# A dense pass over node rows in ten small steps a unit, with four accumulator banks in place of eight

**Trace summary.** The page is one execution under the profiler, slowest core; times in us unless marked ns, Lnnn a source line. Parts: engine busy times, 40 slices in busy tenths (PEclk is TensorE's granted clock), DMA queues, the critical chain, the costliest instruction groups (busy, mean ns, idle before and its releaser), DMA issues. The chain is left out here.

```text
span 4437.5 us, 54781 instructions
## 1 busy us (share of the span) xinstructions
PE 2908.7 (66%) x13218; PEld 2095.1 (47%) x13218; DVE 2588.8 (58%) x7447; ACT 1853.7 (42%) x4985; POOL 2531.6 (57%) x2608
## 2 busy tenths in 40 slices
PE   3555547888888888856566547875453333994695
PEld 2333324666666666634333324553443332984453
DVE  5555545666666666657666656885444664005884
ACT  0000005555555555536555553332443554331485
POOL 5777753444444444414355547885776875772376
PEclk9777777888887888868777768897666565675555
DMA  3444432222222222226545554332554554551342
GB/s 98 111 113 108 114 93 70 84 85 85 83 84 81 83 86 83 84 68 185 148 113 156 159 149 117 107 109 79 154 162 128 158 150 123 156 162 40 114 150 76
DMA packets 748530, 500.12 MB, mean 113 GB/s; under 512 B 52376, under 2 KB 705665, under 8 KB 748228
## 3 DMA queue, kind: packets, MB, share of 16 engines
q1 hardware_dynamic: 689926, 435.12, 33.8%
q0 software_dynamic: 51200, 49.58, 4.9%
q10 hardware_dynamic: 7200, 13.14, 1.0%
HBM read 330.24 MB, written 210.09 MB: 122 GB/s over the span
## 5 line engine op out<-in xcount | busy, mean ns | idle before, releaser
L1141 POOL TENSOR_TENSOR dense_u<-dense_x,c_b_p 125x1024 f32<-125x1024 f32 x100 | 235.0, 2350 | 695.5 <-DMA dense_x<-in_x 695.5
L1234 PE MATMUL dense_psO<-row_out,dense_x1T 128*125 128x130 f32 x1600 | 377.9, 324 | 16.2 <-DVE dense_out L1345 12.2
L1996 PE MATMUL conv_psA<-c_L_gnn_W,conv_agg 128*128 128x128 f32 x800 | 186.9, 428 | 301.9 <-DVE conv_agg L2044 301.9
L1235 PE MATMUL dense_psO<-hidden_out,dense_hT 128*125 128x130 f32 x1600 | 363.9, 315 | 0.0
L1234 PEld LDWEIGHTS dense_psO<-row_out,dense_x1T 128*125 128x125 f32 x1600 | 308.8, 233 | 99.7 <-issue 97.2
L366 DVE TENSOR_SCALAR h_hot_w<-h_row_nof,h_partsf 128x1024 bf16<-128x1024 int16 x400 | 175.4, 492 | 256.8 <-PE h_ps L412 256.4
L1996 PEld LDWEIGHTS conv_psA<-c_L_gnn_W,conv_agg 128*128 128x128 f32 x800 | 173.6, 329 | 315.7 <-DVE conv_agg L2044 315.7
L1372 POOL DMA_INDIRECT found<-node_table,src_ix x200 | 289.7, 1449 | 53.5 <-issue 46.8
L2443 POOL DMA_INDIRECT out<-b_out,out_ix x200 | 199.4, 997 | 184.3 <-ACT b_out L2432 124.0
L1235 PEld LDWEIGHTS dense_psO<-hidden_out,dense_hT 128*125 128x125 f32 x1600 | 296.8, 230 | 0.0
L557 POOL DMA_INDIRECT l_src<-d,found x200 | 248.1, 1241 | 70.5 <-issue 54.9
(11 more groups left out here) (376 smaller groups left out, 8108.4 us busy)
## 6 DMA issues: line engine op xcount, KB each, us to landing
dense_x<-in_x SPq DMA_DIRECT2D x100, 500.0 KB
out<-dense_out SPq DMA_DIRECT2D x100, 500.0 KB
s<-chain_s_x SPq DMA_DIRECT2D x75, 512.0 KB, 4.5
b_x<-d SPq DMA_DIRECT2D x100, 256.0 KB, 3.0
h_dst<-in_dst_ext ACTq DMA_DIRECT2D x50, 256.5 KB
s<-h_rows SPq DMA_DIRECT2D x50, 256.0 KB
d<-h_rows SPq DMA_DIRECT2D x50, 256.0 KB
b_src<-s SPq DMA_DIRECT2D x50, 256.0 KB
```

What stands on the lines that cost most here:

```text
L1141: pool.tensor_tensor(self.u[:, b], self.x[:, b], self.k.c["b_p"][0:self.P, 0:D].unsqueeze(1).to_broadcast([self.P, UT, D]), ALU.add).then_ ...
L1234: pe.matmul(self.tile(b, t), self.x1T[:, b, h, at:at + P], self.k.row_out[:], start=(t == lo), stop=False, skip_group_check=True)
L1235: last = pe.matmul(self.tile(b, t), self.hT[:, b, h, at:at + P], self.k.hidden_out[:], start=False, stop=(t == hi - 1), skip_group_check=True)
L1996: last = pe.matmul(psA[j][:, at], agg[:, j, at], c[weight][:], start=True, stop=True, skip_group_check=True)
```

**Timings so far.**

- time, median of 3 (lowest, highest): 4414.64 us (4397.06, 4426.2)
- the profiled execution, its span: 4439.24 us, 4437.5 us
- busy over the span: PE, DVE, ACT, POOL: 66%, 58%, 42%, 57%
- 720 to 1920 us: PE, DVE, ACT, POOL busy: 1037.35, 754.29, 683.24, 506.18 us
- 720 to 1920 us: granted clock, DMA share: 0.82, 0.26
- granted clock at 1202 to 1206 us: 1.00
- granted clock at 1206 to 1208, 1208 to 1210 us: 0.81, 0.50

**Reference program.**

```python
x = _layernorm(x + relu(agg0 @ Wp.T + bp + x))                       # no edge: agg0 = 0
x = _layernorm(x + relu(((1 + eps) * x + neigh) @ W1 + b1) @ W2 + b2) # no edge: neigh = 0
x = _layernorm(x + h2(x))   # h = relu(agg @ W + b) + h, twice; no edge: a constant row
x = _layernorm(x + elu(agg3 + bias))                                 # no edge: a constant row
```

**Modification.**

- A unit is now a sequence of steps at fixed offsets. A unit starts every 10 steps, and its last step, the store, is at 28, so three are in flight. The engines' lists are one loop over steps each.
- There are two banks for turned rows and the hidden product (`psT`, one for each half), and two for z (`psZ`). z no longer stays in its bank: ScalarE copies each group to SBUF, squares it from there, and later multiplies each of the 8 row tiles by the gain. The product with `mix` starts a fresh bank, and VectorE adds it to the scaled z, which is stored.
- `mixer` now holds the factors of the two constant rows with the last norm in them. `u` and `out` are gone, and `t`, `x1`, `square`, `x1T`, `hT`, `stats` and `mixT` have one buffer.
- GpSimd issues one gather of `found` for every six steps, as before two for a unit. Nothing of the dense pass moves to another stage.

Old methods, shown above, are left out of the diff.

```diff
@@ -114,11 +114,15 @@
...
             sb(n, [D, 1]) for n in ("first_bias", "second_bias", "conv_bias", "elu_bias", "pair_twice"))
-        k.mix = sb("mix", [2 * UT, UT * (D + 2)])
+        k.mix = sb("mix", [2 * UT, UT * D])
         prepare_weights(k)
         dense_constants(k)
+        lasting = {n: nc.alloc_semaphore(f"dense_{n}") for n in DenseRows.SINGLE}
+        lasting.update({n: [nc.alloc_semaphore(f"dense_{n}{b}") for b in (0, 1)] for n in DenseRows.PAIRED})
         graph_and_scores(k)
-        dense_pass(k)
+        with ExitStack() as inner:
+            k.dense = DenseRows(k, lasting, inner, "dense", args["x"], k.out)
+            dense_pass(k)
         softmax0(k)
         attention0_sum(k)
         chain_pass(k, "chain_s", D, k.tiles, k.s[0], None)
...
+            wide = k.mix[:].rearrange("p (t f) -> p t f", f=D)
             for t in range(UT):
-                dve.tensor_scalar(wide[:, t, 0:D], rows[0:2 * UT, 0], c["identity"][0:2 * UT, 2 * t:2 * t + 1], 0.5, ALU.mult, ALU.mult).then_inc(s["block"], 1)
-            dve.tensor_scalar(rows[:, 2], rows[:, 1], 0.5, None, ALU.mult).then_inc(s["spread"], 1)
-            dve.wait_ge(s["block"], 1 + UT)
-            dve.wait_ge(s["spread"], 1)
+                dve.tensor_scalar(wide[:, t], rows[0:2 * UT, 0], c["identity"][0:2 * UT, 2 * t:2 * t + 1], None, ALU.mult).then_inc(s["block"], 1)
+            dve.wait_ge(s["block"], UT)
             for t in range(UT):
-                dve.scalar_tensor_tensor(wide[:, t, 0:D], rows[0:2 * UT, 2], c["identity"][0:2 * UT, 2 * t + 1:2 * t + 2], wide[:, t, 0:D], ALU.mult, ALU.add)
+                dve.scalar_tensor_tensor(wide[:, t], rows[0:2 * UT, 1], c["identity"][0:2 * UT, 2 * t + 1:2 * t + 2], wide[:, t], ALU.mult, ALU.add)
             dve.wait_ge(s["columns_ready"], 1)
             dve.tensor_scalar(k.row_out[:, D:D + 1], ps[0][:, 0:1], 4.0 / D, None, ALU.mult)
             dve.tensor_scalar(k.row_out[:, D + 1:D + 2], ps[1][:, 0:1], 4.0 / D, None, ALU.mult)
...
@@ -1081,338 +1081,301 @@
...
-              "x1T_kept", "hidden_ready", "hT_ready", "z_ready", "square_ready", "dots_kept", "size_ready", "sdz_ready", "rz_ready",
-              "gap2_ready", "variance2", "sd2_ready", "r2_ready", "mix_ready", "mixT_ready", "mixT_kept", "dot3_ready", "gap3_ready",
-              "variance3", "sd3_ready", "r3_ready", "rr_ready", "gain_ready", "full_ready", "out_ready"]
+              "x1T_kept", "hidden_ready", "hT_ready", "z_ready", "z_kept", "square_ready", "size_ready", "sdz_ready", "rz_ready",
+              "gap2_ready", "variance2", "sd2_ready", "r2_ready", "dot3_ready", "gap3_ready", "variance3", "sd3_ready", "r3_ready", "rr_ready",
+              "gain_ready", "scaled_ready", "mixT_ready", "mixT_kept", "rest_ready", "out_ready"]
     PAIRED = ["loaded", "stored_out"]
+    PARTS = 10
+    GROUPS = ((0, 3), (3, 6), (6, 8))
 
     def __init__(self, k, s, ctx, tag, source, final):
         self.k, self.s, self.source, self.final = k, s, source, final
         self.units = k.n_nodes // (UT * DENSE_P)
+        self.parts = self.PARTS * self.units + 32
+        self.at = {"sync": -14, "gpsimd": -14, "vector": -14, "scalar": -14, "tensor": -14}
         P = self.P = DENSE_P
+        half = self.half = UT // 2 * P
 
...
-        self.stats = sb("stats", [P, 2, UT, 6])
-        self.x1T, self.hT = sb("x1T", [D, 2, 2, UT // 2 * P]), sb("hT", [D, 2, 2, UT // 2 * P])
-        self.small = {n: sb(n, [P, 2, UT]) for n in ("diff", "gap", "both", "var1", "sd1", "r1", "size", "rz", "gap2", "var2", "sd2", "r2",
-                                                     "dot3", "gap3", "var3", "sd3", "r3", "rr", "gain")}
-        self.dots, self.mixer = sb("dots", [P, 2, UT, 2]), sb("mixer", [P, 2, UT, 2])
-        self.mixT = sb("mixT", [2 * UT, 2, P])
-        self.psT = [ctx.enter_context(k.nc.psum_tensor(f"{tag}_psT{b}", [D, CH], F32)) for b in (0, 1)]
-        self.psO = [[ctx.enter_context(k.nc.psum_tensor(f"{tag}_psO{b}{n}", [D, CH], F32)) for n in range(3)] for b in (0, 1)]
-
-    GROUPS = ((0, 3), (3, 6), (6, 8))
-
...
+    def unit(self, n, offset):
+
+        u, rest = divmod(n - offset, self.PARTS)
+        return u if rest == 0 and 0 <= u < self.units else None
 
...
+    def group(self, bank, n, width):
+
+    def sync(self, sp, count):
+        s = self.s
+        for n in range(self.at["sync"], min(self.at["sync"] + count, self.parts)):
+            u = self.unit(n, -14)
+            if u is not None:
+                if u > 1:
+                    sp.wait_ge(s["t_ready"], u - 1)
+                sp.dma_start(self.x[:, u % 2], self.rows_of(self.source, u)).then_inc(s["loaded"][u % 2], 16)
+            u = self.unit(n, 28)
+            if u is not None:
+                sp.wait_ge(s["out_ready"], 3 * u + 3)
+                sp.dma_start(self.rows_of(self.final, u), self.z[:, u % 2, :, 0:D]).then_inc(s["stored_out"][u % 2], 16)
+        self.at["sync"] += count
+
...
+    def gpsimd(self, pool, count):
+        s = self.s
+        for n in range(self.at["gpsimd"], min(self.at["gpsimd"] + count, self.parts)):
+            u = self.unit(n, 0)
+            if u is not None:
+                pool.wait_ge(s["loaded"][u % 2], 16 * (u // 2 + 1))
+                if u > 0:
+                    pool.wait_ge(s["x1_ready"], u)
+                pool.tensor_tensor(self.t[:], self.x[:, u % 2], self.k.c["b_p"][0:self.P, 0:D].unsqueeze(1).to_broadcast([self.P, UT, D]),
+                                   ALU.add).then_inc(s["bias_added"], 1)
+        self.at["gpsimd"] += count
+
+    def vector(self, dve, count):
+        s, m, P = self.s, self.small, self.P
+        for n in range(self.at["vector"], min(self.at["vector"] + count, self.parts)):
+            u = self.unit(n, 20)
+            if u is not None:
+                b = u % 2
+                dve.wait_ge(s["sd3_ready"], u + 1)
+                if u > 1:
+                    dve.wait_ge(s["mixT_ready"], u - 1)
+                dve.reciprocal(self.mixer[:, b, :, 1], m["sd3"][:, b]).then_inc(s["r3_ready"], 1)
+                dve.wait_ge(s["r3_ready"], u + 1)
+                dve.tensor_tensor(self.mixer[:, b, :, 0], m["r2"][:, b], self.mixer[:, b, :, 1], ALU.mult).then_inc(s["rr_ready"], 1)
+                dve.wait_ge(s["rr_ready"], u + 1)
+                dve.scalar_tensor_tensor(m["gain"][:, b], self.mixer[:, b, :, 0], 2.0, m["rz"][:, b], ALU.mult, ALU.mult).then_inc(s["gain_ready"], 1)
+            u = self.unit(n, 1)
+            if u is not None:
+                dve.wait_ge(s["bias_added"], u + 1)
+                dve.scalar_tensor_tensor(self.t[:], self.t[:], 0.0, self.x[:, u % 2], ALU.max, ALU.add).then_inc(s["t_ready"], 1)
+                dve.wait_ge(s["t_ready"], u + 1)
+                for t in range(UT):
+                    last = dve.bn_stats(self.stats[:, t], self.t[:, t])
+                last.then_inc(s["stats_ready"], 1)
+            u = self.unit(n, 2)
+            if u is not None:
+                b = u % 2
+                dve.wait_ge(s["stats_ready"], u + 1)
+                dve.tensor_tensor(m["diff"][:, b], self.stats[:, :, 1], self.stats[:, :, 4], ALU.subtract)
+                dve.tensor_tensor(m["both"][:, b], self.stats[:, :, 2], self.stats[:, :, 5], ALU.add).then_inc(s["joined"], 1)
+                dve.wait_ge(s["joined"], u + 1)
+                dve.tensor_tensor(m["gap"][:, b], m["diff"][:, b], m["diff"][:, b], ALU.mult).then_inc(s["squared_gap"], 1)
+                dve.wait_ge(s["squared_gap"], u + 1)
+                dve.scalar_tensor_tensor(m["var1"][:, b], m["both"][:, b], 1.0 / 32, m["gap"][:, b], ALU.mult, ALU.add).then_inc(s["variance1"], 1)
+            u = self.unit(n, 22)
+            if u is not None:
+                dve.wait_ge(s["mixT_ready"], u + 1)
+                if u > 0:
+                    dve.wait_ge(s["rest_ready"], 3 * u)
+                dve.tensor_copy(self.mixT[:], self.psT[0][0:2 * UT, 0:P]).then_inc(s["mixT_kept"], 1)
+            u = self.unit(n, 4)
+            if u is not None:
+                b = u % 2
+                dve.wait_ge(s["sd1_ready"], u + 1)
+                dve.reciprocal(m["r1"][:, b], m["sd1"][:, b]).then_inc(s["r1_ready"], 1)
+            u = self.unit(n, 14)
+            if u is not None:
+                dve.wait_ge(s["square_ready"], u + 1)
+                dve.tensor_reduce(m["size"][:, u % 2], self.square[:], mybir.AxisListType.X, ALU.add).then_inc(s["size_ready"], 1)
+            for g, (lo, hi) in enumerate(self.GROUPS):
+                u = self.unit(n, 24 + g)
+                if u is not None:
+                    b = u % 2
+                    dve.wait_ge(s["scaled_ready"], u + 1)
+                    dve.wait_ge(s["rest_ready"], 3 * u + g + 1)
+                    dve.tensor_tensor(self.z[:, b, lo:hi, 0:D], self.z[:, b, lo:hi, 0:D], self.group((g + 1) % 2, g, D), ALU.add).then_inc(s["out_ready"], 1)
+            u = self.unit(n, 16)
+            if u is not None:
+                b = u % 2
```

(189 more changed lines are left out.)

197 lines of the change are left out of this document (14 added, 183 removed).

**Estimate beforehand.** The prediction took the ScalarE–TensorE hand-over in the dense pass as the bound: 4415 us plus 220 for the longer turn plus 100 for the lower clock is 4735. It predicted 4730 us, 4590 to 4880 in 8 cases of 10.

**After the run.** Slower: a run takes 10.2% more time than it did.

The changed kernel takes 4860.19 us, median of 4 runs (4851.6 to 4869.92), against 4411.59 us for the kernel before in the same comparison (4397.06 to 4426.2). The ratio is 1.1017, 95% interval 1.0975 to 1.106: 449 us slower. The time lies inside the predicted range, 130 us above the likeliest value.

A forecast was written before the change was run, and what follows sets the result against it.

The forecast's parts named there:

- the hand-over between ScalarE and TensorE: Dense pass: this sets the turn, 12.4 us a unit, though TensorE looks like the limit at 86% busy.
- about 11 us of work a unit: Dense pass: ScalarE's own work after the change, with z scaled and evacuated there; its waits do not vanish.
- the added work: ScalarE in the dense pass: eight z scalings (2.43 us for x1 rows) and three z copies, about 0.47, 0.47, 0.37 us.
- The ring at the full clock: ScalarE's fixed order through one dense-pass turn: 14.6 us a unit against 12.4, adding 220 us over 100 units.
- the clock's term: TensorE in the dense pass: idling lowers the granted clock, stretching its work by 1 us a unit, 100 us in all.
- a single gap: Dense pass before the change: TensorE idle time right before the granted clock stood at 0.50, from 1208 to 1210 us.
- a partial stretch of 4 us of work: TensorE's 4 us in the dense-pass chain should stretch by a further 1 us a unit at the lower clock.
- The way to the other side: Dense pass: other units' work fills ScalarE's waits, near 11 us a unit, about 4290 us; faster by over 1% given 0.08.

**Why the prediction was right, and where it was too low.**

**The main cause.** The change puts the passing of one unit between ScalarE and TensorE into a single ring without slack, in which TensorE pauses several times a turn and does the turning and both hidden products at the low clock. In the kernel before, squares, size and roots belong to a unit one or two turns older than the one being turned, and TensorE runs z products of the older unit while ScalarE works. In the changed kernel ScalarE's list takes a unit's z at once: keep, square, wait for the size, take the root, and only then scale the next unit's x1. A turn of the profiled executions grew from 12.37 to 16.79 us, 437 us over 99 turns, and the kernel became 449 us slower. Two parts of the ring were taken out with all work done and with the changed kernel's own banks and buffers. Moving the scaling of z by one step, into ScalarE's wait for z products, took 0.90 us off the turn (4783.61 us for 4860.19), some 0.2 us of it where TensorE sets the pace, at a mean clock of 0.79 for 0.74. Four unused matmuls a unit in TensorE's idle places, into a bank of their own, raised the granted clock from 0.74 to 0.99 and took off 1.61 us (4712.57 us). Both took off 2.49 us (4622.29 us), where the change had added 4.41. The 1.61 us is what the low clock costs in the changed kernel. It need not all have been added by the change, since the kernel before stood at 0.82 and not at 0.99, and unused matmuls were not tried in it. The remaining 1.9 us were not taken out by any run. In the trace of the kernel with both edits they stand beside waits of ScalarE such as 1.36 us for the size. How much of them belongs to the list's order and how much to the fewer buffers that call for this order stays open.

**That TensorE, at 86% busy, was not the limit, and the hand-over between ScalarE and TensorE was: right.** After the change TensorE is 71% busy, ScalarE 64%, and the turn is longer. Walking through ScalarE's list was the method that worked.

**That ScalarE gets about 11 us of work a unit: right, and it is not the cause.** ScalarE is busy 128.39 of 200 us, 10.8 us in a turn of 16.8. With seven of the eight new scalings left out, 2.1 us of work, the turn fell by 0.85 us alone (4785.17 us). The kernel before with eight copies a unit more, put where ScalarE waits for the hidden product, took 4385.6 us for 4411.12 us. The prediction began its case with the added work. What counted was where in the list it stood.

**The ring at the full clock, 14.6 us: about right.** The prediction followed ScalarE's list through one turn and added up its items. Scale x1 2.4, scale z 2.4, square 1.06 for the estimated 1.0, reduction 1.17 for 1.3 and wait 1.75 for the first z products for the 1.7 forecast came about as said. With the unused matmuls, at a clock of 0.99, the turn was 15.17 us. From the second relu to the end of the x1 scaling it took 10.65 us in the mean of 60 turns, where the forecast has 10.5. From there to the end of the second relu it took 4.49 us for 4.1. In that stretch ScalarE waits 0.81 us a turn for a small VectorE operation that is held up (74.8 us in 92 turns), a term the forecast didn't have.

**The step that failed is the size of the clock's term.** The prediction added 1 us a unit for a clock that falls after idle time. In most turns of the changed kernel the clock is 0.50 through all of the turning and both hidden products. The products then took 3.70 us, and 1.94 us with the clock at 0.99. Turning took 1.93 us, and 1.07 us with it. In one such turn the stretch from the end of the x1 scaling to the end of the second relu took 6.3 us (1510.37 to 1516.71 us), and with the unused matmuls it took 4.3 us (1512.94 to 1517.28 us). In the mean of 60 turns of each trace it took 6.15 and 4.49 us. The forecast had 4.1 us for it and 1 us for the clock. So the clock cost 1.7 us a unit in the mean, 2.0 us in a turn with all of it at 0.50, and not 1 us. The missing 0.7 us is, over 100 units, about 70 of the 130 us between 4730 and 4860. The 0.4 us that the stretch takes beyond 4.1 us even at the high clock is another 40. The prediction had noted 0.50 behind a single gap and priced a partial stretch of 4 us of work, although the ring gave TensorE several pauses in a row: 71% busy at a mean clock of 0.75, against 86% at 0.84 before.

The Trainium skill, "TensorE: Matmul & The Clock Gate", section "What's actually happening", says that only two levels are granted, 1.2 and 2.4 GHz. By that, the trace agrees: the stretches of the turn shown stand at 0.50 or 1.00, and the 0.78 is a stretch that holds the fall.

**The way to the other side, that small steps would fill ScalarE's waits, did not come.** Each engine's list is still one fixed order, and small steps filled nothing in it: ScalarE waits about 6 us a turn of 16.8 (16.8 less 10.8), about as long as before (5.3 us, 12.4 less 7.1 of work). By the prediction's own numbers (1.4 us less for each of 100 units, from 4415 us) that way gives 4275 and not 4290 us, which changes nothing here.

**What to carry to other kernels.**

Cost a reordering by walking one turn along the list of the engine that hands work to and fro, and ask of each item how long ago its input was started. An item whose input was started just before it puts that whole latency into the turn, while work put into a wait can cost nothing (eight copies, 2.4 us of work, in a 3 us wait: no loss). When such a ring gives TensorE pauses, price all of its matmuls behind the pauses at the granted clock of 0.50, not a part of them. Before giving a result buffer two jobs, such as intermediate and source of the store, look at how long the store holds it: with a root moved behind the x1 scaling, ScalarE stood 2.06 us in a turn waiting for one. And read a wait's total beside the wait that it replaces: with the unused matmuls 114.6 us of waiting bore the store's name, and without the store ScalarE would have waited nearly as long for the z products (1.89 us a turn in all, for 1.84 us).

**What the runs showed of the hardware that was not expected.**

- Unused matmuls made the kernel faster: four a unit, some 4 us of TensorE's time in a turn, brought the clock from 0.74 to 0.99 and saved 1.61 us a turn; the changed kernel went from 4860.19 to 4712.57 us, 3%. Likewise the kernel before became 0.7% faster with eight copies added, and its clock in the dense pass rose from 0.82 to 0.86 (720 to 1920 us); by which way the copies did this was not tried.
- A VectorE operation on 125 by 8 elements took 0.17 us in the kernel before and 1.82 us in the changed one, and it ends with GpSimd's addition of 2.35 us (1510.52 + 2.35 = 1512.87 us, 1511.14 + 1.75 = 1512.89 us). Where ScalarE took the root of the size behind the x1 scaling, on top of the early z scaling and the unused matmuls, another such operation took 2.07 us, and the kernel went from 4622.29 to 4827.96 us: the keep of the turned rows, which follows it, came 2.2 us later behind the x1 scaling in the mean of 60 turns, as much as the turn grew. The Trainium skill, "SBUF — State Buffer", section "Who interferes with whom", says that a VectorE instruction with two SBUF inputs contends with a GpSimd instruction that reads SBUF, and that the later one blocks until the first is done. By that, the trace agrees: both stretched operations read two SBUF tiles, and the reciprocal ahead of the second, with one input, took 0.20 us beside the same addition. That the addition holds them up was not tested by taking it away.
- The store from z, whose rows lie 130 floats apart in SBUF, took more packets: 836036 in the whole kernel for 748530, 875 more for each of 100 units. SyncE's issue of it took 0.81 us for 0.27. In the changed kernel this cost almost nothing (1.8 us of waiting in 1500), and with the unused matmuls little more. With the root moved as well, the store starts later and ScalarE waited 136.4 us for it in 85 turns, 1.6 us a turn; how much of that is due to the packets was not tried.
